# A convolution kernel with GroupNorm on 8 cores: bursts of 32 and 16 chunks, two-chunk batches from chunk 30, and b2's part added by GpSimd

**Profile.** How to read it: one execution, slowest core, us unless ns; L and a number is a source line. 1 busy time by engine, 2 the same in 40 slices (tenths; PEclk the granted TensorE clock), 3 DMA queues, 4 the chain that set the end, 5 groups by cost and what they waited for, 6 DMA issues and landing times.

```text
span 311.8 us, 5792 instructions; the slowest of 8 cores (309.1 to 311.8 us)
## 1 busy us (share of the span) xinstructions
PE 259.3 (83%) x2428; PEld 141.4 (45%) x2428; DVE 205.9 (66%) x347; ACT 135.0 (43%) x134; POOL 56.8 (18%) x68
## 2 busy tenths in 40 slices
PE   0200068999999999999999999999999999999981
PEld 0000067855544555455455445445445535535461
DVE  0678978985754556658658546856845855856585
ACT  1200000076556775375275457257257437435500
POOL 0100000173212333032032123023023213000000
PEclk9999999999999999999999999999999999999997
DMA  7999999800000000146466208688670569635346
GB/s 175 310 344 342 336 343 308 308 1 0 2 0 2 0 1 2 69 136 190 146 208 180 91 2 240 190 245 247 182 248 2 169 216 244 214 138 171 137 165 241
DMA packets 12554, 51.03 MB, mean 164 GB/s; under 512 B 1392, under 2 KB 1392, under 8 KB 10608
## 3 DMA queue, kind: packets, MB, share of 16 engines
q1 hardware_dynamic: 12384, 50.34, 50.6%
q10 hardware_dynamic: 144, 0.32, 0.4%
HBM read 33.88 MB, written 16.78 MB: 162 GB/s over the span
## 4 chain that ended last, share of the span: by engine, by line
PE 55%; DVE 25%; DMA 14%; issue 4%; DVEq 1%; SPq 0%
PE slots L523 26%; DMA image<-x 14%; DVE sums L385 10%; PE slots L497 9%; DVE image L373 8%; PE slots L502 7%; PE slots L507 7%; PE slots L544 6%; DVE stats L428 3%; DVE image L415 2%; PE slots L558 1%; DVE image L401 1%; DVEq L329 1%; SPq L237 0%; DVE early L330 0%
## 5 line engine op out<-in xcount | busy, mean ns | idle before, releaser
L301 ACT ACTIVATE hid<-slots,small 128x1024 f32<-128x1024 f32 x128 | 131.1, 1123 | 147.2 <-PE slots L507 147.2
L523 PE MATMUL slots<-hid,small 128*64 128x512 f32 x512 | 117.8, 599 | 0.0
L373 DVE STREAM_TRANSPOSE image<-slots 128x512 f32<-128x512 f32 x64 | 65.8, 1056 | 66.6 <-PE slots L523 66.6
L293 POOL TENSOR_SCALAR xh<-image,nmean 128x512 fp32r<-128x512 f32 x61 | 54.5, 895 | 155.0 <-PE slots L507 152.1
L523 PEld LDWEIGHTS slots<-hid,small 128*64 128x64 f32 x512 | 33.8, 136 | 65.4 <-issue 52.0
L497 PE MATMUL slots<-xh,w1h 64*128 64x512 f32 x256 | 54.9, 417 | 3.5 <-DVE image L373 3.5
L502 PE MATMUL slots<-xh,w1l 64*128 64x512 f32 x256 | 51.6, 389 | 0.0
L507 PE MATMUL slots<-xl,w1h 64*128 64x512 f32 x256 | 51.6, 389 | 0.0
L428 DVE BATCH_NORM_STATS2 stats<-image 128x6 f32<-128x512 f32 x64 | 39.2, 679 | 15.1 <-DMA image<-x 15.1
L385 DVE SCALAR_TENSOR_TENSOR sums<-slots,bias,sums 128x256 f32<-128x256 f32 x96 | 38.7, 475 | 14.8 <-PE slots L544 14.8
L367 DVE SCALAR_TENSOR_TENSOR xl<-image,nmean,xh 128x512 fp32r<-128x512 f32 x64 | 47.8, 797 | 0.8 <-POOL xh L293 0.7
(11 more groups left out here) (31 smaller groups left out, 32.2 us busy)
## 6 DMA issues: line engine op xcount, KB each, us to landing
image<-x SPq DMA_DIRECT2D x15, 1024.0 KB, 12.4
sums<-xo SPq DMA_DIRECT2D x24, 512.0 KB, 6.4
out<-sums SPq DMA_DIRECT2D x24, 512.0 KB, 5.4
image<-xo SPq DMA_DIRECT2D x8, 512.0 KB, 7.8
out<-image SPq DMA_DIRECT2D x4, 512.0 KB, 2.8
out<-image SPq DMA_DIRECT2D x8, 256.0 KB, 3.1
image<-x SPq DMA_DIRECT2D x1, 512.0 KB, 11.1
image<-x SPq DMA_DIRECT2D x2, 256.0 KB, 7.7
```

The costliest lines, as they stand in the source:

```text
L293: nc.gpsimd.tensor_scalar(xh[:, c % RING_X], image[:, c], nmean[:], 1.0, ALU.add, ALU.mult).then_inc(high_ready, 1)
L301: nc.scalar.activation(hid[:, u % KEPT], h_of(u), ACT.Gelu, bias=b1[:, u % SETS:u % SETS + 1]).then_inc(gelu_done, 1)
L373: V.transpose(turned(c), y_of(c)).then_inc(transposed, 1)
L523: last = T.matmul(y[i * C:(i + 1) * C], w2[:, m], hid[:, u % KEPT, i], start=m == 0, stop=m == SETS - 1)
```

**Starting point.**

| | before |
|---|---|
| median of 3 runs | 312.94 us (312.80 to 313.21) |
| profiled execution, its own time | 313.62 us |
| its span (slowest core; all: 309.1 to 311.8) | 311.8 us |
| TensorE busy / VectorE / ScalarE / GpSimd | 83% / 66% / 43% / 18% |
| TensorE busy in 84 to 312 us, per 20 us | 19.4 to 20.0 us, until 280 us |
| TensorE waiting in 84 to 312 us | 3.5 us for transposes (12 times), 1.1 us once |
| granted TensorE clock | 0.99 of full speed |
| two-chunk batch with a small group (first mm1 at 280.10, of the next batch at 289.25) | 9.15 us |
| xl split on VectorE, 128 x 512 | 797 ns mean |

**Task.**

```python
# x: (8, 64, 256, 256) float32, HID = 256, patches of 4 x 4
x = x + conv(group_norm(x, G=32, eps=1e-5))
def conv(x):
    h = gelu(einsum('bchw,oc->bohw', x, w1) + b1)          # 64 -> 256
    y = einsum('bchw,oc->bohw', h, w2) + b2                # 256 -> 64
    yf = rfft2(patches(y), norm='ortho') * cweight         # per channel, 4 x 4 patches
    return unpatch(irfft2(yf, s=(4, 4), norm='ortho'))
```

**Change tried.** Bursts now cover the first 32 chunks (eight bursts of 4 channel positions, products of 512 columns) and then 16 chunks (four bursts as before); there are still 12 bursts and 24 groups of the same size. Batches have three chunks up to chunk 29 and two from there on (27 batches where there were 22), and the bursts run in batches 11 to 22 one after the other, the small groups in 23 and 24. In SBUF, GpSimd adds b2's part to the x that was loaded, in its own program behind the xh of batch b and ahead of the xh of batch b+1; VectorE then adds z to the whole group in one operation. The loads of the small groups' x are issued behind the stores of groups 20 to 25. A two-chunk batch does mm2 of one chunk ahead of the filter and of the other behind it.

```diff
@@ -24,7 +24,7 @@
 BLK = CW // SQ
 CH, CL = C // SQ, SQ
 QUARTERS = P // SQ
-BATCHES = (16, 16, 16)
+BATCHES = (32, 16)
 
 
 BURSTS = [(sum(BATCHES[:b]), chunks, cl, CW // (chunks * BLK)) for b, chunks in enumerate(BATCHES)
@@ -44,14 +44,15 @@
 EVERY = CHUNKS // GROUPS
 RING = 4
 SUMS = 8
-MID_BURSTS = {b: k for k, b in enumerate((6, 7, 8, 9, 11, 12, 13, 14, 16, 17, 18, 19))}
-MID_SMALLS = {20: IN_BURSTS, 21: IN_BURSTS + NI}
-BEHIND = {24 + n: 9 + 2 * n for n in range(8)}
+MID_BURSTS = {b: k for k, b in enumerate(range(11, 23))}
+MID_SMALLS = {23: IN_BURSTS, 24: IN_BURSTS + NI}
+BEHIND = {24: 20, 25: 21, 26: 22, 27: 23, 28: 24, 29: 24, 30: 25, 31: 25}
 
 STAT = 6
 FREQS = PATCH * (PATCH // 2 + 1) * 2 * 2
 SEL = CH * 2
-BIASES = CH * CL // QUARTERS + CL // HALVES
+BIAS_OF = [CH * sum(burst[3] for burst in BURSTS[:k]) for k in range(len(BURSTS) + 1)]
+BIASES = BIAS_OF[-1] + CL // HALVES
 PARTS = (HID, SETS * C, SETS, BIASES, BIASES, SEL, CL, P, POS)
 TRIPLE = 3
 HALF_CHUNK = STAT // TRIPLE
@@ -68,7 +69,7 @@
 TWO = 2
 THREE = 3
 
-CHUNKS_OF = [THREE] * 20 + [TWO] * 2
+CHUNKS_OF = [THREE] * 10 + [TWO] * 17
 FIRST_OF = [sum(CHUNKS_OF[:b]) for b in range(len(CHUNKS_OF))]
 UNITS = CHUNKS * SETS
 SLOTS = 4
@@ -112,8 +113,8 @@
 
 def bias_channels():
 
-    bursts = [[ch * CL + cl + QUARTERS * m + p // SQ for cl in range(0, CL, QUARTERS * 2) for ch in range(CH)
-               for m in range(2)] for p in range(P)]
+    bursts = [[ch * CL + cl + QUARTERS * m + p // SQ for _, _, cl, fours in BURSTS for ch in range(CH)
+               for m in range(fours)] for p in range(P)]
     smalls = [[p // SQ % CH * CL + cl + HALVES * m + p // C for cl in range(0, CL, PART) for m in range(PART // HALVES)]
               for p in range(P)]
     return np.concatenate([bursts, smalls], axis=1)
@@ -193,6 +194,7 @@
         gelu_done = sem("gelu_done")
         mm2_done = sem("mm2_done")
         transposed = sem("transposed")
+        biased = sem("biased")
         z_ready = sem("z_ready")
         z_added = sem("z_added")
 
@@ -284,14 +286,34 @@
             pool.wait_ge(var_ready, 1)
             nc.gpsimd.tensor_tensor(rstd[:], var[:], nhalf[:], ALU.pow).then_inc(rstd_ready, 1)
 
-            pool.wait_ge(nmean_ready, 1)
-            pool.wait_ge(high_ready, THREE)
-            for c in range(THREE, CHUNKS):
+            def split_high(c):
+
                 if c >= RING_X:
 
                     pool.wait_ge(mm1_done, SETS * (c - RING_X + 1))
                 nc.gpsimd.tensor_scalar(xh[:, c % RING_X], image[:, c], nmean[:], 1.0,
                                         ALU.add, ALU.mult).then_inc(high_ready, 1)
+
+            def add_bias(n):
+
+                pool.wait_ge(xo_in[n % SUMS], 16 * (n // SUMS + 1))
+                fours = BURSTS[n // NI][3]
+                for ch in range(CH):
+                    for m in range(fours):
+                        at = BIAS_OF[n // NI] + fours * ch + m
+                        part = sum_of(n)[:, ch, m * CW // fours:(m + 1) * CW // fours]
+                        last = nc.gpsimd.tensor_scalar(part, part, bias[:, at:at + 1], 1.0, ALU.add, ALU.mult)
+                last.then_inc(biased, 1)
+
+            pool.wait_ge(nmean_ready, 1)
+            pool.wait_ge(high_ready, THREE)
+            pool.wait_ge(bias_ready, 1)
+            for b in range(1, len(CHUNKS_OF)):
+                for c in range(FIRST_OF[b], FIRST_OF[b] + CHUNKS_OF[b]):
+                    split_high(c)
+                if b in MID_BURSTS:
+                    for i in range(NI):
+                        add_bias(NI * MID_BURSTS[b] + i)
 
         @block.scalar
         def _(act):
@@ -375,19 +397,12 @@
             def add_x_burst(n, b):
 
                 dve.wait_ge(z_ready, n // NI + 1)
-                dve.wait_ge(xo_in[n % SUMS], 16 * (n // SUMS + 1))
-                _, _, cl, fours = BURSTS[n // NI]
-                for ch in range(CH):
-                    for m in range(fours):
-                        of = slice(m * CW // fours, (m + 1) * CW // fours)
-                        at = CH * cl // QUARTERS + fours * ch + m
-                        part = sum_of(n)[:, ch, of]
-                        last = V.scalar_tensor_tensor(part, z_of(n, b)[:, ch, of], bias[:, at:at + 1], part,
-                                                      ALU.add, ALU.add)
-                last.then_inc(z_added, 1)
+                dve.wait_ge(biased, n + 1)
+                part = sum_of(n)
+                V.tensor_tensor(part, z_of(n, b), part, ALU.add).then_inc(z_added, 1)
 
             def small_bias(cl, m):
-                at = CH * CL // QUARTERS + cl // HALVES + m
+                at = BIAS_OF[-1] + cl // HALVES + m
                 return bias[:, at:at + 1]
 
             def add_x_small(n, b):
@@ -566,9 +581,6 @@
                 if done == 0:
 
                     pe.wait_ge(transposed, first + SMALL)
-                if done in (1, 2):
-
-                    pe.wait_ge(z_added, MID_SMALLS[len(CHUNKS_OF) - 1] + done)
                 if done >= STEP_BANKS:
 
                     pe.wait_ge(z_added, FIRST_LAST + done - STEP_BANKS + 1)
@@ -612,7 +624,7 @@
                 units = range(SETS * first, SETS * (first + CHUNKS_OF[b]))
                 for u in units:
                     mm1(u)
-                for u in units[:THREE]:
+                for u in units[:CHUNKS_OF[b]]:
                     mm2(u)
                 if b in MID_BURSTS:
                     free_mid(b)
@@ -621,7 +633,7 @@
                     free_mid(b)
                     for i in range(NI):
                         convolve(MID_SMALLS[b] + i, b)
-                for u in units[THREE:]:
+                for u in units[CHUNKS_OF[b]:]:
                     mm2(u)
 
             idle(IDLE_END, ORDERS[-1][0])
```

**After the run.** The edit cost 10.5% of the run time.

| | before | after |
|---|---|---|
| median | 312.87 us (4 runs, 312.54 to 313.21) | 345.68 us (4 runs, 345.40 to 346.19) |
| ratio, 95% interval | | 1.105 (1.1031 to 1.1069) |
| spans of the cores | 309.1 to 311.8 us | 335.5 to 343.9 us |
| granted clock, mean of a core | 0.993 to 0.999 | 0.950 to 0.974 |
| TensorE / VectorE / GpSimd busy | 83% / 66% / 18% | 80% / 59% / 27% |

The change costs 32.8 us. In some executions a die ran at a lower clock and took some per cent longer; these are left out of the times here. The page after, slowest core: busy tenths of 40 slices (8.6 us each), DMA share and TensorE clock.

A forecast was written before the change was run, and what follows sets the result against it. It took a load-to-add loop, 12.7 us per burst batch against TensorE's 8.15, to bound the bursts: 307 us at TensorE's pace plus ten turns of 4.5 us (45 us) gave 352 us, range 336 to 367.

The forecast's parts named there:

- TensorE's pace alone would make the change a win, 307 us.: Whole kernel: if no xh waits on a load, TensorE's work alone sets about 307 us; chance of faster 0.07.
- The load now holds up GpSimd, xh, xl, transpose and add.: Burst batches: four-buffer ring puts next burst's second load behind this burst's z add; xh, xl, transpose, add wait; 45 us.
- A turn takes 12.7 us.: Burst batches: one loop from add through load (0.4 issue, 6.4 landing) to next add takes 12.7 us; TensorE needs 8.15.
- xl twice 1.5 us, and GpSimd's two additions 1.4 us.: Inside one loop turn: VectorE's two xl take 1.5 us together, GpSimd's two additions of b2's part 1.4 us.
- Ten turns are slow, the first is not.: Twelve bursts: the first two have their x early; ten turns pay 4.5 us each, 45 us.
- If TensorE's clock falls, above 360 us.: Burst stretch: if TensorE's clock falls in the new gaps, the kernel takes above 360 us in place of 352.

**Why the prediction was right, and which of its terms were off.**

The main cause of the 32.8 us is the place of b2's additions in GpSimd's program. There they wait for the load of the second x, and the xh of the next batch stands behind them; VectorE makes xl from that xh ahead of its transposes and adds; and the load is issued only once the add one batch earlier has let SyncE go on in its program. So one load per batch, with all that follows it, became a loop that turns once per batch: 12.12 us in the mean on the slowest core. With the xh put ahead of the additions in GpSimd's program, and nothing else changed, the same ten distances took 7.96 us in the mean and the kernel 305.1 us in place of 345.7: ten times 4.16 us are 42 us, and 41 us were measured. With the additions cut to one column, the wait for the load kept (the rest of b2's part is left out of the result), a turn took 10.6 us and the kernel 330.6 us. Neither the traffic nor the additions as such are the cause: with the xh ahead, all additions were still there, and the core moved 272 GB/s where it had moved 168. And with b2's additions put on GpSimd in the kernel before, its bursts and batches kept, eight burst batches waited for the loop and the kernel took 326.6 and 328.6 us, 14 us more than before.

1. *TensorE's pace alone would make the change a win, 307 us.* Right, and 2 us high: 305.1 us with the loop cut. The forecast gave every two-chunk batch with a burst 8.15 us. With the filter's products of 512 columns it took 7.8 us, and only with those of 256 columns, in the last four bursts, 8.1. With b2's part back on VectorE, and the rest of the change kept, the kernel took 0.979 of the time before.

2. *The load now holds up GpSimd, xh, xl, transpose and add.* Right, link by link, but for one reason: the forecast said that SyncE issues the load behind the add since the ring has four buffers, and in the turn read the buffer had been free for 5 us when the load went out. The load stood behind the add by SyncE's program alone. A load issued ahead of that wait, or a larger ring, might shorten the loop; neither was tried. The forecast took it from the order of waits in the code alone, since no row of before could show it (VectorE's xl had waited 0.7 us for xh in all; after, 60.1 us).

3. *A turn takes 12.7 us.* It took 12.12 in the mean, between 11.5 and 13.1 from one burst to the next on the slowest core. The load was the term that was mis-sized. Its 6.4 us came from one row, and all loads of the second x before agree with it (6.3 us in the median of 120 to 280 us). After, the ten loads in the loop took 4.9 to 6.0 us, 5.4 in the mean, from their issue until GpSimd went on; on the core with the shortest turns (11.5 us) the median of all such loads was 4.9 us. A store still went out 0.4 us ahead of the load, another store and another load within 3 us behind it, as before; why it landed a microsecond sooner is not shown. That error and the next, on xl and the additions, have opposite signs and in part cancel. The Trainium skill, "DMA: Bandwidth & Descriptors", section "Anatomy of one DMA — SWDGE (gpsimd) path", fits one transfer by about 2.0 us plus its bytes over 436 GB/s, an estimate of 3.2 us for 512 KB; the fit is of transfers that GpSimd issues, while here SyncE issues them. The store that went first in a burst before landed in 3.2 us, as by that fit; the load issued 0.4 us behind it took 6.4 us and those of the loop 5.4 us, so for them the fit is short by 2 to 3 us, and a sum with 3.2 us for the load would have come out near 320 us.

4. *xl twice 1.5 us, and GpSimd's two additions 1.4 us.* Both slightly small. Two xl took 1.33 us with GpSimd quiet, 1.83 with one xh beside them and up to 2.27 with an addition beside them too. The additions were two per group, 1.36 us, in the first eight bursts, but four of 256 columns, 1.84 us, in the last four. The adds of z, with one operand in PSUM, took 1.18 to 1.22 us each in the changed kernel, and 1.23 us with the loop cut, where GpSimd worked beside them. The Trainium skill, "SBUF — State Buffer", section "Who interferes with whom", says that a VectorE instruction with two SBUF inputs contends with a GpSimd instruction that reads SBUF, and that one with at most one SBUF input, outside the two-port modes, does not. The traces agree on both: xl has two inputs in SBUF, the add of z one. What the contention adds to the two xl is no more than 0.5 to 0.9 us of a turn. With the loop cut two xl still took 1.6 to 1.9 us in most burst batches, but there VectorE had the time.

5. *Ten turns are slow, the first is not.* Right: the four buffers hold the x of the first two bursts before either begins, and the first distance between bursts was 7.76 us.

6. *If TensorE's clock falls, above 360 us.* The clock fell, to a mean of 0.84 between 253 and 303 us on the slowest core (1.00 up to 175 us, while TensorE was never idle), but this branch of the forecast failed: the time stayed at 345.7 us. From 186 to 302 us VectorE on that core had one kind of wait only:

```profile
DVE xl L389 <- POOL xh L294: 59.4, 10, 6.7
```

It never waited for TensorE, so a slower TensorE only used up slack that the loop had made. Behind the bursts, from 303 to 330 us, the clock was still 0.94 with TensorE busy throughout; what that costs (6% of 27 us is an estimate of 1.6 us) was not tried by itself.

The range held the time. The centre, 352 us, was 6 us high, which is 10 turns x 0.6 us; outside the turns the sum was within 1 us or so.

**What to carry to other kernels.**

When work that waits for a load moves to an idle engine, look at what stands behind it in that engine's program. An in-order engine passes its wait on to everything it makes, and a busy share of 18% says nothing of that. Follow the wait around until it comes back to the issue of the load, add up the loop, and compare it with the time that the busiest engine needs for the same round; here one change of order in one engine's program is worth 40 us. Look also at the issue of the load itself: it can stand behind a wait that its buffer does not need. And judge the parts of a change by themselves: the new bursts and batches were worth 6.5 us (306.8 us with b2's part on VectorE) and the addition on GpSimd some 2 us more (305.1 us), both hidden under an order of instructions.

**What the runs showed of the hardware that was not expected.**

In the changed kernel TensorE was granted less than full speed in parts of the stretch where it stood idle for about 2.4 us in each batch; the page of the slowest core shows slices at 0.6 of full speed. Timeline of TensorE in one such batch, behind the wait, and the same 4 us by engine (columns as above, the clock third from the end):

```profile
217.08 0.50 PE L512 MATMUL slots<-xh,w1h 64*128 64x512 f32 x2 [2.29 <-DVE sums L402]
217.39 0.58 PE L517 MATMUL slots<-xh,w1l 64*128 64x512 f32 x2
217.72 0.68 PE L522 MATMUL slots<-xl,w1h 64*128 64x512 f32 x2
218.21 0.80 PE L512 MATMUL slots<-xh,w1h 64*128 64x512 f32 x2
218.77 0.66 PE L517 MATMUL slots<-xh,w1l 64*128 64x512 f32 x2
219.20 0.66 PE L522 MATMUL slots<-xl,w1h 64*128 64x512 f32 x2
```

```profile
217.00:221.00 4.00, 3.92 (x18) 2.58 (x18) 2.02 (x2) 2.22 (x2) 0.00 (x0) 0.57 0.72 190
```

The granted clock is 0.57 of full speed there, so most of these 4 us ran at 1.2 GHz, the lower of the two levels, and rows of L517 and L522 that took 0.42 to 0.43 us one batch earlier took up to 0.66 and 0.68. TensorE had been busy for 1.2 of the 4 us ahead of it. The wait by itself does not tell when the clock falls: in that batch before, behind a wait of 2.44 us, it was full. In the kernel whose loop was cut, the clock of all cores was 0.994 or more.

Thirty-two filter products of 32 x 512 kept TensorE busy for less time by the trace than sixty-four of 32 x 256, 1.14 us against 1.49, for the same amount of work. With the loop cut, the batches with the wider products were shorter by the same 0.3 us, 7.8 us against 8.1.
